# Sparse experts: each indirect write on GpSimd waits for a count of TensorE's turns or up products

**Trace summary.** The page is one execution under the profiler, slowest core; times in us unless marked ns, Lnnn a source line. Parts: engine busy times, 40 slices in busy tenths (PEclk is TensorE's granted clock), DMA queues, the critical chain, the costliest instruction groups (busy, mean ns, idle before and its releaser), DMA issues.

```text
span 703.7 us, 14133 instructions
## 1 busy us (share of the span) xinstructions
PE 621.0 (88%) x4964; PEld 514.0 (73%) x4964; DVE 510.1 (72%) x1498; ACT 427.5 (61%) x1149; POOL 377.4 (54%) x531
## 2 busy tenths in 40 slices
PE   4989989888899889999999999864998988989794
PEld 3978868675589645678888877642898988989662
DVE  6493589899857778675669696761887787868467
ACT  3626579749644488677766656420468787968620
POOL 6516848955500227334536878675016655656654
PEclk9999989999999999999999999986999999999998
DMA  8998023100200140087001115332428787777393
GB/s 310 335 298 293 5 57 121 61 1 1 49 1 2 30 195 2 1 289 269 2 1 52 68 51 191 129 119 103 148 101 265 242 281 254 279 246 239 111 365 144
DMA packets 47681, 100.49 MB, mean 143 GB/s; under 512 B 7381, under 2 KB 27942, under 8 KB 46228
## 3 DMA queue, kind: packets, MB, share of 16 engines
q1 hardware_dynamic: 40356, 82.33, 34.6%
q0 software_dynamic: 7248, 17.18, 6.7%
HBM read 60.04 MB, written 43.12 MB: 147 GB/s over the span
## 4 chain that ended last, share of the span: by engine, by line
PE 51%; DVE 22%; ACT 10%; issue 6%; POOL 5%; another core or an unknown queue 5%; DMA 0%; DVEq 0%; POOLq 0%; ACTq 0%
PE bank L351 9%; PE bank L353 9%; PE bank L352 8%; PE bank L3652 3%; PE bank L2668 3%; PE bank L2640 3%; DVE X L3462 2%; PE bank L2658 2%; DVE st L384 1%; PE bank L1371 1%; ACT p6n L2704 1%; POOL hl L1238 1%; PE bank L1358 1%; DVE w7l L3148 1%
## 5 line engine op out<-in xcount | busy, mean ns | idle before, releaser
L3865 POOL DMA_INDIRECT rows_out<-ye,di x87 | 92.7, 1066 | 64.5 <-ACT ye L3742 41.3
L3325 POOL DMA_INDIRECT slots_in<-row,si x64 | 65.3, 1020 | 23.6 <-issue 16.7
L2704 ACT ACTIVATE p6n<-sc6n,mn6n 128x128 f32<-128x128 f32 x128 | 50.3, 395 | 38.7 <-DVE mn6n L2749 34.7
L351 PE MATMUL bank<-x7h,w7h 128*96 128x192 f32 x232 | 63.0, 271 | 9.7 <-DVE h L3809 6.1
L2807 POOL TENSOR_SCALAR p6n<-p6n,ri6n 128x128 f32<-128x128 f32 x120 | 44.2, 386 | 47.5 <-DVE ri6n L2763 47.1
L351 PE MATMUL bank<-w7h,h7h 96*128 96x256 f32 x164 | 50.2, 306 | 17.7 <-issue 10.2
L352 PE MATMUL bank<-x7l,w7h 128*96 128x192 f32 x232 | 59.2, 255 | 0.1
L353 PE MATMUL bank<-x7h,w7l 128*96 128x192 f32 x232 | 59.3, 256 | 0.0
L398 POOL TENSOR_TENSOR rs<-ve,neghalf 128x2 f32<-128x2 f32 x32 | 23.3, 729 | 58.3 <-DVE ve L392 58.0
L3148 DVE TENSOR_TENSOR w7l<-w7f,w7h 128x640 fp32r<-128x640 f32 x60 | 49.2, 821 | 4.0 <-issue 1.7
L351 PEld LDWEIGHTS bank<-w7h,h7h 96*128 96x128 f32 x164 | 32.0, 195 | 22.3 <-issue 16.5
(11 more groups left out here) (475 smaller groups left out, 2222.8 us busy)
## 6 DMA issues: line engine op xcount, KB each, us to landing
w7f<-in_w SPq DMA_DIRECT2D x64, 320.0 KB
xe<-slots_in SPq DMA_DIRECT2D x29, 432.0 KB
slots_in<-zt SPq DMA_DIRECT2D x7, 1728.0 KB, 18.5
rows_out<-zt SPq DMA_DIRECT2D x8, 1024.0 KB, 10.5
rw<-rows_out SPq DMA_DIRECT2D x4, 2048.0 KB
w0raw<-in_w SPq DMA_DIRECT2D x3, 768.0 KB
wo<-in_w_o SPq DMA_DIRECT2D x1, 2048.0 KB
raw<-in_w SPq DMA_DIRECT2D x2, 704.0 KB
```

What stands on the lines that cost most here:

```text
L351: T.matmul(out, lh, rh, start=first, stop=False, **kw)
L2704: a = A.activation(m.p6n[q % 5][:, i, :], m.sc6n[q % 3][:, i, :], ACT.Exp, bias=m.mn6n[q % 5][:, i:i + 1], scale=-1.0, accum_out=m.su6n[q ...
L3325: G.indirect_dma_start(out=m.buf_in, out_offset=bass.IndirectOffsetOnAxis(ap=m.si7[:, t, j:j + 1], axis=0), in_=m.row7[:, t, :], in_offset ...
L3865: G.indirect_dma_start(out=m.buf_out, out_offset=bass.IndirectOffsetOnAxis(ap=m.di7[:, q:q + 1], axis=0), in_=m.ye7[q % NY][:], in_offset= ...
```

**Starting point.**

| | us |
|---|---|
| three runs: median (lowest to highest) | 712.38 (710.48 to 713.65) |
| profiled execution | 705.51 |
| its span, first to last instruction | 703.7 |
| TensorE, VectorE, ScalarE, GpSimd busy in the span | 621.0, 510.1, 427.5, 377.4 |

**Computes.**

```python
logits = x @ gate_w
routing_weights, selected = top_k(logits, 8)
routing_weights = softmax(routing_weights)
gate = ragged_dot(rows_sorted_by_expert, gate_proj_w, group_sizes)
up = ragged_dot(rows_sorted_by_expert, up_proj_w, group_sizes)
down = ragged_dot(silu(gate) * up, down_proj_w, group_sizes)
out = sum over the 8 experts of a row of down * routing_weight
```

**Change tried.** Before each indirect write GpSimd waits for one more count: for q = 3j of the turn semaphore at 2j+10 (turns numbered from 0: turn 2j+9), for q = 3j+1 of the up semaphore at 2j+7 (up product of step 2j+6), for q = 3j+2 of the turn semaphore at 2j+11 (turn 2j+10); counts above 58 are cut to 58.

```diff
--- before.py
+++ after.py
@@ -3862,6 +3862,11 @@
             if q % 6 == 0:
                 G.wait_ge(*meta.at(5 * (q // 6) + 5))
             G.wait_ge(*ye.at(q + 1))
+            j, i = divmod(q, 3)
+            if i == 1:
+                G.wait_ge(*up.at(min(ns, 2 * j + 7)))
+            else:
+                G.wait_ge(*xt.at(min(ns, 2 * j + (10 if i == 0 else 11))))
             G.indirect_dma_start(
                 out=m.buf_out, out_offset=bass.IndirectOffsetOnAxis(ap=m.di7[:, q:q + 1], axis=0),
                 in_=m.ye7[q % NY][:], in_offset=None, bounds_check=NONE - 1,
```

**Predicted.** It took late news of TensorE's products, behind GpSimd's back-to-back indirect writes, to cost the experts' stage 19.9 us, with GpSimd the next bound. From the median, 712.4 - 10.9 = 701.5, forecast 702 us, range 692 to 716.

**After the run.** The edit saved 0.9% of the run time.

The median of 11 runs is 706.35 us, against 712.38 us for 11 runs of the kernel before beside them: a ratio of 0.991 with an interval of 0.989 to 0.994, some 6 us faster. Some executions are slower at a lower granted clock; ratios here are of the others alone, so that a ratio can differ a little from the quotient of two medians, and e6_head's profile is of such a slower execution. The profiled execution took 702.4 us (span 700.6), against 705.5 before.

A forecast was written before the change was run, and what follows sets the result against it.

The forecast's parts named there:

- The cause: Sparse experts: TensorE's semaphore updates get through badly while GpSimd issues indirect DMAs back to back; updates 2.75 and 3.18 us late.
- One write held in four steps: GpSimd's queue: of six writes in four steps only one is truly held, starting 1.08 us later.
- What that gives back: ScalarE before `sg` and `x7h`: of 2.44 us idle in four steps, 0.19 us is left.
- a sign that the writes do not delay the update: Named sign of being wrong: `sg` and `x7h` as late as before, with GpSimd held.
- What is late next: Experts' steps: GpSimd becomes the bound at 9.36 us per four steps, against 10.37 before; 10.9 us saved.
- The moved write's length: GpSimd's indirect writes: a moved one may change by -0.42 to +0.42 us; no change taken.
- Landing later: Ring of `ye` slots, each used again eight writes on: a delay of 1 us is hidden.
- The tail: End of the experts' stage: counts capped at 58, closing writes run on, so the end moves with TensorE's.
- The router's wait: VectorE's `top`, beside the router's back-to-back scatters: its wait of 12.55 us would still be there.
- Full pace: Rival, 20%: no update late and no hold left in the experts' steps; all 19.9 us return, 692.5 us.
- The rival of no effect: Rival, 17%: waits are met anyway, or two writes in four steps are held, 10.44 us; about 713 us.
- The slow rival: Rival, 13%: GpSimd as bound with three of six writes held, 11.52 us per four steps; 725 us.

The follow-up runs named there:

- e6_head: The kernel after, plus waits for up products of TensorE ahead of six of the router's last 27 scatters: 697.19 us, ratio 0.975 to the kernel before.
- e1_sp: The kernel before, with the 87 result writes issued by SP's queue as plain 128-row writes to fixed places, none by GpSimd: 684.99 us, ratio 0.961.
- e10_plain: The kernel before, with the 87 indirect writes replaced on GpSimd's own queue by plain 128-row writes to fixed places: 682.39 us, ratio 0.963.
- e12_third: The kernel before, with the third of each three indirect writes issued by SP as a plain write into a spare tensor: 689.67 us, ratio 0.973.
- e7_tiny1: The kernel before, with a memset of one column on GpSimd ahead of every write: 714.67 us, ratio 1.003.

**Why the prediction was right, and where its steps failed.**

The forecast of 702 us with faster at 70% came out at 706.35, faster by 0.9%: 6 us in place of 10.9. That the time lies in the range says little, since the range of 692 to 716 us holds the time before, 712.38, too. By its steps:

**The cause holds.** That the news of a product is late while GpSimd issues one indirect write behind another is shown by e1_sp, e10_plain and e12_third. The 2.13 us read as the stage's own best pace was right too: 92.1 / 43 = 2.14.

**One write held in four steps: right for a part, and mis-sized.** The settled part has one hold in six writes, other parts one in three. It was to make a gap of 0.30 + 1.08 = 1.38 us and makes 1.78 to 1.79. With that, GpSimd's six writes take 0.98 + 1.56 + 4 x 0.98 + 5 x 0.30 + 1.79 = 9.75 us, not the 9.36 of the sum. Measured are 9.79. GpSimd sets the pace there, but not alone: its hold awaits a product of TensorE, whose news a row of writes has held up.

**What that gives back: this step failed.** I had `sg` and `x7h` lose 0.19 us per four steps, under 8 us over the stretch; over the 43 steps they lose 18.5 of the 21.9 us before. The hold opens one gap in six writes, and the five writes behind it are a row again, in which updates are late. A single hold does not cure a row, it cuts it once. In e12_third, with some 1.1 us ahead of every write, ScalarE stands 0.8 us in all before the two over the same steps. `sg` and `x7h` nearly as late as before, with GpSimd held, is also what I had named as a sign that the writes do not delay the update. It was a bad sign to choose: e1_sp shows that they do, and the held writes still ran in rows.

**What is late next: incomplete.** I named GpSimd alone. The trace also shows `own` on VectorE, `w7l` behind it, and TensorE standing for `w7l`, and a stretch at the lower clock behind that. Between 9.79 us in the settled part and 43 steps at 4 x 2.50 = 10.02 us lie single long steps such as step 25 and the parts with a hold at each third write; how much belongs to each was not worked out. The profiled pair gains 3.8 us of the 10.9, the medians 6.0; where those 6.0 arise, one profile of each kernel can't tell.

**The moved write's length** cost nothing: the mean went from 1066 to 1036 ns, although one in six in the settled part takes 1.56 us (the earlier trace rows have up to 1.40). **Landing later** was hidden: `ye` stood idle 3.4 us in all, 1.8 of it for products of TensorE. **The tail** gave a little back, as told above: 3.8 us earlier at the last turn, 3.1 at the end of the span. **The router's wait** was to stay as it was. In the profile after, `top` doesn't wait at all:

```profile
478.33 0.23 DVE L3378 TENSOR_REDUCE top<-bank 1x1 f32<-1x88 f32 x1
```

Of the eleven profiles with that stage unchanged six have the wait, of 9.7 to 19.2 us, and five don't. So the 12.55 us was one execution's, and no sign to go by.

**The rivals.** Full pace didn't come: the hold that makes gaps is itself GpSimd time. The rival of no effect, by its second branch (two writes in four steps held, 10.44 us), shows in part: where GpSimd is held at each third write it takes 5.20 us for three and so 10.4 for four steps, no better than before. The slow rival's 11.52 us shows nowhere: in the 43 steps no six writes in a row take more than 10.7 us.

The Trainium skill (DMA: Bandwidth & Descriptors, Rules for kernel authors) advises issuing a DMA early and waiting late, which would have made this change slower; the measurement goes the other way (0.991): here it is the issue that holds other engines up.

**What to carry to other kernels.**

Before believing that an engine waits for a late product, compare the end of the product with the moment the reader starts: if they differ by microseconds, look for who is issuing indirect DMAs on GpSimd in an unbroken row at that time. Break such a row where its owner has time, by a wait on the engine that is being held up, and see in the trace that the wait really holds; a pause that is too short, or a count that is met before it is asked, changes nothing. Best is to have fewer indirect DMAs, so that pauses come by themselves: in e12_third, with a third of them taken away (and their rows left out of the sums), all of the loss in the 43 steps was gone. And take the pace from several executions: kernels with the same code in these steps differ here by as much as the change gains.

**What the runs showed of the hardware.**

- While GpSimd issues indirect DMAs 0.30 us apart, TensorE's semaphore updates reach their readers late: 1.66 us on the mean for `x7h` over the 43 steps before, 13.15 us for one `sg` beside the router's scatters. With 1.04 to 1.12 us between them, each behind a `ye`, they don't (0.06 us). ScalarE's updates reached VectorE in 0.03 us even then. Why was not found: no view shows the path that the updates take.
- A memset of one column, 0.14 us, fits into the 0.30 us between two indirect writes without moving them (e7_tiny1).
